# Scores head by head within a tick, layer norms applied by ScalarE, and a plain maximum for unmasked units

### What is the reference?

```python
def _layernorm(x, axis=-1, eps=1e-05):
    m = jnp.mean(x, axis=axis, keepdims=True)
    v = jnp.var(x, axis=axis, keepdims=True)
    return (x - m) / jnp.sqrt(v + eps)

# attention, per batch entry: q, k (with rope) and v from x @ Wqkv
att = jnp.einsum('bhqd,bhkd->bhqk', q, k) * scale
att = jnp.where(causal[None, None], att, -jnp.inf)
att = jax.nn.softmax(att, axis=-1)
out = jnp.einsum('bhqk,bhkd->bhqd', att, v)
...
return out @ Wo + bo

# network: three cycles
tf = _coupling_net(out, ...)          # four layers, gelu, sigmoid at the end
coupling = BASE_COUPLING + adaptive_range * (0.7 * gf + 0.3 * tf - 0.5) * 2.0
out = out + coupling * _twist(out)

# the whole
x = x + _L0_attn_ref(_layernorm(x), ...)
x = x + _L0_ffn_ref(_layernorm(x), ...)
```

### What was edited?

Three parts. The scores of a tick are issued one head at a time, with the units, the product with V and the bank-7 job between them, and ACT's list of a tick is reordered in the same way, with the copy out of bank 7 in the tick in which PE fills it. The application of both layer norms, (x - mean) * rstd, 128 instructions in all, goes from DVE to ACT as an activation with a scale and a bias for each token; POOL makes that bias, -mean * rstd, in two further small instructions. For units wholly under the diagonal DVE uses tensor_reduce in place of tensor_tensor_reduce with a mask of zeros.

```diff
--- before.py
+++ after.py
@@ POOL, std: layer norm statistics
-                pool.wait_ge(rs_ready, 2 * count + 1)
+                pool.wait_ge(rs_ready, 4 * count + 1)
                 g.tensor_tensor(r, r, power[:, blocks], ALU.pow).then_inc(rs_ready, 1)
+                pool.wait_ge(rs_ready, 4 * count + 2)
+                g.tensor_tensor(shift_n[:, n, blocks], mv[:, n, blocks, 0], r, ALU.mult).then_inc(rs_ready, 1)
+                pool.wait_ge(rs_ready, 4 * count + 3)
+                g.tensor_scalar(shift_n[:, n, blocks], shift_n[:, n, blocks], -1.0, None, ALU.mult)\
+                    .then_inc(rs_ready, 1)
@@ ACT
+            def apply(count, n, src, t, rs_ready, out_ready):
+                act.wait_ge(rs_ready, 4 * count)
+                a.activation(xn[:, t], src[:, t], ACT.Identity, bias=shift_n[:, n, t:t + 1],
+                             scale=rstd[:, n, t:t + 1]).then_inc(out_ready, 1)
+
+            def norms(b, t):
+                if live(b + PAST) and t in LN2_APPLY:
+                    n, f = LN2_APPLY[t], b + PAST
+                    for q in (n, n + 1):
+                        apply(2 * f + n // 4 + 1, 1, res, q, n2_rs, n2)
+                if live(b + LATER) and APPLY <= t < APPLY + 4:
+                    for q in range(2):
+                        apply(b + LATER + 1, 0, xn, 2 * (t - APPLY) + q, n1_rs, n1)
...
-            def exponentials(b, step):
+            def exponential(b, step, h):
                 w = sum(block_w for _, block_w, _ in STEPS[step % NS][1])
-                for h in range(HG):
-                    pair, n = h // 2, exp_at(b, step, h)
...
@@ ACT, tick
-                from_bank7(b, t - 1)
                 if t <= LAG and live(b + PAST):
...
                 if live(b):
-                    exponentials(b, t)
+                    exponential(b, t, 0)
                 if live(b + NEXT):
                     split(b + NEXT, t)
+                if live(b):
+                    exponential(b, t, 1)
+                norms(b, t)
+                if live(b):
+                    exponential(b, t, 2)
+                from_bank7(b, t)
+                if live(b):
+                    exponential(b, t, 3)
@@ DVE
-            def apply(count, n, src, t, mv_ready, rs_ready, out_ready):
-                dve.wait_ge(mv_ready, count)
-                dve.wait_ge(rs_ready, 2 * count)
-                v.tensor_scalar(xn[:, t], src[:, t], mv[:, n, t, 0:1], rstd[:, n, t:t + 1],
-                                ALU.subtract, ALU.mult).then_inc(out_ready, 1)
...
@@ DVE, max_unit
-                off = CW + P - w if i // 4 == c else 0
+                off = CW + P - w
                 dve.wait_ge(a_mm, n + 1)
                 bank = ps[:, n % 3, 0:w]
-                v.tensor_tensor_reduce(out=bank, in0=bank, in1=mask[:, off:off + w], scale=1.0,
-                                       scalar=NEG, op0=ALU.add, op1=ALU.max,
-                                       accum_out=mx[:, g % 2, j, u:u + 1]).then_inc(a_free, 1)
+                if i // 4 == c:
+                    v.tensor_tensor_reduce(out=bank, in0=bank, in1=mask[:, off:off + w], scale=1.0,
+                                           scalar=NEG, op0=ALU.add, op1=ALU.max,
+                                           accum_out=mx[:, g % 2, j, u:u + 1]).then_inc(a_free, 1)
+                else:
+                    v.tensor_reduce(out=mx[:, g % 2, j, u:u + 1], in_=bank, axis=AX.X, op=ALU.max)\
+                        .then_inc(a_free, 1)
@@ PE, tick (scores now take one head h, with the same waits and matmuls for it)
                 units(share(k, 4, 0))
                 if live(b):
                     scores(b, t, 1)
-                units(share(k, 4, 1))
                 if live(b) and (LAG <= t < F_AT or t >= F_AT + LAG):
                     times_v(b, t - LAG)
                 if live(b + PAST) and t < LAG:
                     times_v(b + PAST, NX + t - LAG)
+                units(share(k, 4, 1))
+                if live(b):
+                    scores(b, t, 2)
                 units(share(k, 4, 2))
                 into_bank7(b, t)
+                if live(b):
+                    scores(b, t, 3)
                 units(share(k, 4, 3))
```

More of the change, by code:

```diff
@@ L221, in program @@
         rstd = sb("rstd", [P, 2, TB])
+        shift_n = sb("shift_n", [P, 2, TB])
         raw = sb("raw", [P, 3, CW])
@@ L594, in copy_out @@
                 a.activation(osb[:, c * CW:(c + 1) * CW], ps[:, 6, :], ACT.Copy).then_inc(o_free, 1)
-            def exponentials(b, step):
+            def exponential(b, step, h):
                 w = sum(block_w for _, block_w, _ in STEPS[step % NS][1])
-                for h in range(HG):
-                    pair, n = h // 2, exp_at(b, step, h)
[L600 to L604, removed]
+                pair, n = h // 2, exp_at(b, step, h)
+                act.wait_ge(s_mm, n)
+                if h % 2 == 0 and pv_at(b, step, pair) > NP:
+                    act.wait_ge(pv, pv_at(b, step, pair) - NP)
+                a.activation(prob[:, buffer(b, step, pair), h % 2, 0:w], ps[:, s_bank(n), 0:w], ACT.Exp,
+                             scale=float(D) ** -0.5).then_inc(s_free, 1)
             def tick(b, t):
-                from_bank7(b, t - 1)
                 if t <= LAG and live(b + PAST):
@@ L757, in norms @@
             def norms(b, t):
[L758 to L761, removed]
                 f = b + LATER
@@ L769, in norms @@
                         aggregate(0, range(TB), TB * (f + 1), n1_mv)
-                    if APPLY <= t < APPLY + 4:
-                        for q in range(2):
-                            apply(f + 1, 0, xn, 2 * (t - APPLY) + q, n1_mv, n1_rs, n1)
             def tick(b, t):
@@ L921, in max_unit, with scores @@
                    KS[0:ROWS, g, j, c * CW:c * CW + w], True, True).then_inc(a_mm, 1)
-            def scores(b, step, pair):
+            def scores(b, step, h):
                 g, (c, blocks) = step // NS, STEPS[step % NS]
-                if step % NS == 0 and pair == 0:
+                n = exp_at(b, step, h)
+                if step % NS == 0 and h == 0:
                     pe.wait_ge(m_st, 48 * (NG * b + g + 1))
-                if exp_at(b, step, pair) == 1:
+                if n == 1:
                     pe.wait_ge(k_ones, 1)
-                if step == F_AT and pair == 0 and live(b + PAST):
+                if step == F_AT and h == 0 and live(b + PAST):
                     pe.wait_ge(f_act, f_at(b + PAST, CYCLES - 1, 4, NC - 1))
[L931 to L938, removed]
+                if n > 3:
+                    pe.wait_ge(s_free, n - 3)
+                for j, w, off in blocks:
+                    ins = mm(ps[:, s_bank(n), off:off + w], KS[:, g, h, j * P:(j + 1) * P],
+                             QS[:, g, h, (c + 1) * CW - w:(c + 1) * CW], True, True)
+                ins.then_inc(s_mm, 1)
             def times_v(b, step):
```

### What does the profiler show before the change?

How to read it: one execution, slowest core, us unless ns; L and a number is a source line. 1 busy time by engine, 2 the same in 40 slices (tenths; PEclk the granted TensorE clock), 3 DMA queues, 4 the chain that set the end, 5 groups by cost and what they waited for, 6 DMA issues and landing times.

```text
span 1932.6 us, 26289 instructions
## 1 busy us (share of the span) xinstructions
PE 1608.3 (83%) x8384; PEld 654.7 (34%) x8384; DVE 1342.0 (69%) x4116; ACT 1032.1 (53%) x2039; POOL 587.6 (30%) x830
## 2 busy tenths in 40 slices
PE   3479888898889888898888988888888988788766
PEld 1133223343234333433234333433234332233232
DVE  3487698768786788768777777867877677566123
ACT  1126555645655556555656466555655456455623
POOL 3444243401642035411643035410534016110210
PEclk9679899999999999999999999999999999899988
DMA  2724726332265044441363134541353323600300
GB/s 84 117 56 80 119 68 95 73 66 56 81 106 99 15 108 81 81 85 26 112 106 69 44 70 97 97 92 18 105 93 73 46 56 90 89 23 1 95 17 22
DMA packets 103035, 140.61 MB, mean 73 GB/s; under 512 B 14192, under 2 KB 66544, under 8 KB 102896
## 3 DMA queue, kind: packets, MB, share of 16 engines
q1 hardware_dynamic: 102896, 138.92, 36.1%
HBM read 87.23 MB, written 50.86 MB: 71 GB/s over the span
## 4 chain that ended last, share of the span: by engine, by line
PE 51%; ACT 19%; DVE 13%; DMA 7%; issue 6%; POOL 3%; SPq 1%; POOLq 0%; ACTq 0%; DVEq 0%
PE ps L832 50%; ACT prob L603 11%; DVE ps L721 5%; DMA QS<-q_parts_dram 3%; DMA recip_dram<-den 2%; ACT raw L660 2%; ACT raw L655 1%; DVE rec L810 1%; DMA rec<-recip_dram 1%; DVE rec L811 1%; DVE oT L815 1%; DVE oT L813 1%; DMA QS<-shp 1%; ACT parts L581 1%; ACT oT L566 1%
## 5 line engine op out<-in xcount | busy, mean ns | idle before, releaser
L721 DVE CUSTOM_DVE_ANT_0 ps<-ps,mask 128x512 f32<-128x512 f32 (+3 forms) x1536 | 826.3, 580 | 367.9 <-PE ps L832 363.9
L603 ACT ACTIVATE prob<-ps 128x512 f32<-128x512 f32 (+1 forms) x1280 | 633.7, 556 | 442.5 <-PE ps L832 440.5
L832 PE MATMUL ps<-QS,KS 99*128 99x512 bf16 (+3 forms) x1536 | 425.6, 342 | 168.1 <-ACT prob L603 136.5
L832 PE MATMUL ps<-KS,QS 96*128 96x512 bf16 (+3 forms) x1536 | 452.2, 343 | 84.3 <-DVE mx L721 60.2
L508 POOL TENSOR_SCALAR_AFFINE_SELECT prob<-prob 128x256 f32<-128x256 f32 (+1 forms) x384 | 202.4, 528 | 981.1 <-ACT prob L603 980.2
L832 PE MATMUL ps<-prob,V 128*32 128x512 f32 (+3 forms) x3072 | 318.4, 502 | 5.4 <-POOL prob L508 5.4
L832 PEld LDWEIGHTS ps<-KS,QS 96*128 96x128 bf16 x1536 | 146.4, 100 | 433.1 <-DVE mx L721 271.8
L832 PEld LDWEIGHTS ps<-QS,KS 99*128 99x128 bf16 x1536 | 140.0, 100 | 435.1 <-ACT prob L603 341.6
L721 DVE DVE_READ_ACCUMULATOR2_ANT mx<- 128x1 f32 x1536 | 216.6, 141 | 0.2
L832 PE MATMUL ps<-oT,w_s 128*128 128x512 f32 x384 | 190.3, 619 | 0.0
L832 PE MATMUL ps<-prob,w_s 64*128 64x256 f32 (+2 forms) x576 | 158.0, 475 | 8.5 <-ACT prob L652 4.6
(11 more groups left out here) (83 smaller groups left out, 1389.4 us busy)
## 6 DMA issues: line engine op xcount, KB each, us to landing
KS<-k_parts_dram SPq DMA_DIRECT2D x192, 128.0 KB, 6.8
QS<-q_parts_dram SPq DMA_DIRECT2D x192, 128.0 KB, 7.4
q_parts_dram<-parts SPq DMA_DIRECT2D x32, 384.0 KB, 2.9
k_parts_dram<-parts SPq DMA_DIRECT2D x32, 384.0 KB, 2.9
heads_dram<-osb SPq DMA_DIRECT2D x24, 512.0 KB, 3.5
xn<-in_x SPq DMA_DIRECT2D x8, 1024.0 KB, 8.1
res<-in_x SPq DMA_DIRECT2D x8, 1024.0 KB, 6.9
out_y<-res SPq DMA_DIRECT2D x8, 1024.0 KB, 8.3
```

What stands on the lines that cost most here:

```text
L603: a.activation(prob[:, buffer(b, step, pair), h % 2, 0:w], ps[:, s_bank(n), 0:w], ACT.Exp, scale=float(D) ** -0.5).then_inc(s_free, 1)
L721: v.tensor_tensor_reduce(out=bank, in0=bank, in1=mask[:, off:off + w], scale=1.0, scalar=NEG, op0=ALU.add, op1=ALU.max, accum_out=mx[:, g ...
L832: return t_.matmul(dst, lhsT, rhs, start=first, stop=last)
```

### How long did it take before?

| | before |
|---|---|
| median of 3 runs | 1939.58 us (1934.9 to 1940.56) |
| the profiled execution's own time | 1934.34 us |
| its span | 1932.6 us |
| PE matmul busy | 1608.3 us (83%) |
| DVE busy | 1342.0 us (69%) |
| ACT busy | 1032.1 us (53%) |
| POOL busy | 587.6 us (30%) |
| mean granted PE clock | 0.953 of full |
| chain of waits that ended last | PE 51%, ACT 19%, DVE 13%, DMA 7%, issue 6% |

### What was predicted before the run?

The prediction saw no engine full, PE leading and losing time to waits in an ordered list. It summed 1940 - 65 (new order) - 10 (DVE's relief) + 5 (ACT's list) = 1870 us, range 1820 to 1928 us.

### Faster or slower?

The edit saved 3.6% of the run time.

| | before | after |
|---|---|---|
| median | 1940.07 us (4 runs, 1934.9 to 1945.11) | 1869.59 us (4 runs, 1863.83 to 1875.92) |
| ratio after / before | | 0.9638, 95% interval 0.9594 to 0.9681 |
| span of the profiled execution | 1932.6 us | 1874.2 us |
| mean granted PE clock | 0.953 | 0.942 |

A forecast was written before the change was run, and what follows sets the result against it.

The forecast's parts named there:

- The step that named this wait: Exponentials of heads 2 and 3 need a probability buffer freed by V's later product; whole reordering gains some 65 us on PE.
- The step that credited the spread of heads: Paired scores reach ACT in bursts; single heads give each exponential most of a quarter tick; within the reordering's 65 us.
- The +5 us for ACT's new list: ACT waits in its list for POOL's norm factors and bank-7 matmuls before its next exponential; 5 us lost.
- The -10 us for the relief of DVE: DVE sheds 75 to 80 us of work; 10 us counts, through the 60 us that PE waits for maxima.
- 52 us for the norms: DVE loses 128 norm applications of about 0.41 us, 52 us, which ACT takes at a similar cost.
- ACT's 20 idle us in each 50: In frame ticks ACT has 20 us free in each 50, given beside its taking over the norm applications.
- The way to be slower that the prediction named: Norm factors at ticks 8 and 15 and the bank-7 copy delay ACT's exponentials: 1960 us; chance of slower 0.11.

### Why was the prediction right?

It gave 1870 us and 1869.59 was measured. It had the right wait among its reasons, but its terms were off in ways that cancelled, and that the number is met to the microsecond is luck. It summed 65 us gained by the new order, 10 by the relief of DVE and 5 lost in ACT's list. Measured one by one, moving the product with V gave 96 us, spreading the heads on PE nothing clear of noise, ACT's new list cost 18, and the offload (the layer norms on ACT and the plain maxima) gave nothing that was measured.

**The main cause.** The gain is the wait for a probability buffer. There are five buffers of a pair of heads' probabilities. Before, the third exponential of a tick wrote a buffer that V's product of the same tick had to read first, and PE issued that product only after the scores of heads 2 and 3. So ACT stood still until the product ended, 1.73 us (median) from the second exponential to the third, and PE then waited in the next tick for banks that the late exponentials held. A sixth buffer, with all lists left alone, took the kernel from 1938.87 to 1851.73 us (ratio 0.9556) and the 1.73 us to 0.48. Moving V's product ahead of those scores, with nothing else changed, gave 1844.67 us against 1940.66. PE's granted clock was 0.952 and 0.950 in the two traces, 0.953 before, so it had no part in this. The change does the same by its new order.

**The step that named this wait was right, and its size too small.** The prediction said that heads 2 and 3 need a buffer that a product behind them frees, and took 65 us for the whole reordering, half of the 136.5 us that PE waited for exponentials. Of that wait PE got back 81 us (136.5 to 55.5), the reordering alone gave 73 us of time, and the early product alone 96. PE's idle time as a whole fell by 35 us only, since waits for other releasers grew, as the prediction had said some would; the rest of the gain is 23 us of PE's busy time (1608.3 to 1585.0), for which it had no term.

**The step that credited the spread of heads was wrong.** It expected bursts of exponentials to cost, and single heads to cure that. With six buffers ACT ran all four exponentials of a tick in one burst, and the kernel was 87 us faster. With PE's heads spread and V's product early the ratio was 0.9534 (0.9506 to 0.9561), with V's product early and the heads in pairs 0.9519 (0.9492 to 0.9545): no difference that was measured. ACT's idle time for scores, 440 us before, from which the prediction argued, was still 421.7 us in the first of these two, at 1850.25 us.

**The +5 us for ACT's new list was too small.** It holds waits ahead of exponentials. With ACT's list of before under the same PE order the kernel took 1850.25 us, with the new list 1867.97, so the list costs 18 us (about 10 either way, by the intervals). The prediction put it down to norm factors and the copy of bank 7. Putting only that copy back changed nothing that was measured (1866.8 us, changed kernel 1869.59), and the 18 us are there without any norms on ACT. What grew is ACT's wait for GpSimd's rotary remainder, from 10.0 us with the old list to 82.4 with the new one, in which the split that needs it stands ahead of the second exponential. One such wait in tick 9 of frame 4, in the trace after:

```profile
979.47 1.14 POOL L486 TENSOR_TENSOR raw<-rot,parts 128x512 f32<-128x512 f32 x1
```

```profile
980.65 0.63 ACT L591 ACTIVATE parts<-raw 128x512 bf16<-128x512 f32 x1 [3.54 <-POOL raw L486]
981.18 0.47 ACT L622 ACTIVATE prob<-ps 128x384 f32<-128x384 f32 x1
```

ACT idles 3.54 us and the second exponential waits with it. That the split alone makes the 18 us is read from these waits and from the copy's having no effect; it was not run by itself.

**The -10 us for the relief of DVE did not come.** With the reordering alone the ratio was 0.9626 (0.9584 to 0.9667), with the offload added 0.9638 (0.9594 to 0.9681): nothing that was measured, and the intervals leave room for a gain of 9 us at most. PE waited 60.2 us for maxima before, 91.7 with the reordering alone, and 73.1 with the offload too. The relief did shorten this wait by 19 us, but PE's wait for exponentials rose by 17 (38.1 to 55.5), and ACT waited 24.0 us for POOL's norm factors, 8.2 of it once, ahead of the first frame. The relief itself had been priced low, 52 us for the norms by the median of 0.41 us; in the trace their mean was 0.59 us and their busy time 69.9. In the old order the offload alone made the kernel slower, 1984.09 us against 1940.66. Two applications take 1.09 us of ACT in a tick (0.60 us each by themselves), and there ACT's lateness went straight into the next tick: ticks 31 to 35 took 23.8 us, not 19.5. Of these 4.3 us 2.5 were PE's own busy time, at a granted clock of 0.83 and not 0.97, which fell after the first of these ticks had come late. The prediction had argued from ACT's 20 idle us in each 50 that the work was free there. That idle time lay ahead of the third exponential, in a forced wait, and not where the applications stand.

**Why not more.** Ticks 0 to 19 took 86.3 us before and 85.9 after, since ticks 4, 9 and 10 grew by 2.0, 1.9 and 1.8 us. A good part of this is PE's granted clock. Tick 4 of frame 2 and of frame 4 after the change (length, then the busy time of PE, PEld, DVE, ACT and POOL, and the clock third from the end):

```profile
519.04:523.59 4.55, 4.55 (x34) 2.71 (x33) 4.19 (x14) 3.07 (x7) 2.15 (x2) 1.00 0.77 118
952.17:960.78 8.61, 6.63 (x35) 4.00 (x35) 6.61 (x19) 3.28 (x7) 2.32 (x2) 0.80 0.65 119
```

In frames 1 and 2 tick 4 took 4.5 us at full clock. In frames 3 to 6 it took 8.6, and in each of these the clock lay at its lower level for 3.4 us of it. Just before, in frame 4, PE had idled 2.28 us for a maximum, which DVE made only when the reciprocals of the softmax's sums were back from DRAM:

```profile
952.21 1.48 DVE L762 TENSOR_TENSOR oT<-oT,rec 128x512 f32<-128x512 f32 x1 [2.30 <-DMA rec<-recip_dram]
```

That wait alone does not do it: with the copy out of bank 7 put back and nothing else, DVE waited 2.34 us at the same place of frame 4, PE idled 1.53, the clock stayed full and tick 4 took 5.3 us in the mean. In ticks 8 to 11 the clock was 0.88 in the changed kernel and 1.00 before, and they took 23.6 us, not 19.6, with 2.3 us more of PE's busy time. In tick 10 the first score of the next group waits for the maxima's shift to land, and the clock falls 1.1 us later:

```profile
981.94 0.39 PE L849 MATMUL ps<-QS,KS 99*128 99x512 bf16 x1 [1.97 <-DMA QS<-shp]
```

PE's wait for that shift is 25.1 us over the span after, 13.1 before. It is 28.4 with the product alone moved, at 1844.67 us, so it does not by itself explain what the changed kernel lacks against that one. Nor is the reordering what took the gain of these ticks: in its own trace ticks 0 to 19 took 81.5 us. The offload added to it gained 7 us in frame 0 and lost 4.4 in ticks 0 to 19 of the later ones. These two are traces of single executions, the fastest of its four (1857.31 us) and the slowest (1875.92), with medians of 1867.97 and 1869.59, so the split is rough. No experiment shortened one of these waits or held the clock up, and their price stays open.

The way to be slower that the prediction named, ACT held up in its own list with nothing regained on PE, at 1960 us, is what the offload does in the old order, at 1984.

### What carries over to other kernels?

When an engine waits for another in every round of a pipeline, ask first which buffer it waits to write, and where in the other engine's list its reader stands. One buffer more, or the reader moved ahead, was worth 87 and 96 us here, where evening out the bursts was worth nothing that was measured. Total idle time is a poor guide: ACT's wait for scores stayed at 422 of 440 us in a kernel that was 89 us faster. Idle time of an engine is room for more work only at the place in its list where it idles: 1.09 us in eight of 40 ticks, put elsewhere on an engine busy 53%, went with a loss of 43 us in all, part of it through PE's lower clock once the ticks came late. Price an operation by its mean in the trace and not by its median: here 0.59 and 0.41 us. A change of several parts is to be taken apart even when it wins: here one part carried more than the whole, one was neutral and one cost 18 us.

### What was not expected of the hardware?

The plain maximum of 128x512 from PSUM starts every 0.60 us and the masked one, which also writes its bank and has an accumulator read of 0.14 us behind it, every 0.65: the extra read is mostly hidden. The Trainium skill, "VectorE: DVE Perf Modes", section "The perf-mode tier table (the rule you actually need)", has tensor_reduce at its slowest mode only; in this trace it is still the faster of the two forms.

The same (x - mean) * rstd of 128x256 takes 0.60 us on ACT with scale and bias by partition. On DVE it takes 0.40 to 0.50 us in the 89 of 128 cases in which no tensor_tensor of POOL ran beside it; of the 39 with one beside them 35 took 0.81 to 1.36 us. The mean on DVE is 0.59 us, so over the 128 the two engines cost the same (75.6 and 77.4 us as sums of durations).

PE's granted clock fell in ticks that came late, and then made them later: in the offload alone 0.83 over ticks 31 to 35, in the changed kernel 3.4 us at the lower level in tick 4 of frames 3 to 6, which then took 8.6 us and not 4.5.
